# Row maxima taken later on VectorE in two of eight slots, with the short PSUM banks dealt out anew

## What was changed

In slots 0 and 6 of every period, VectorE takes the first maximum immediately ahead of the second one, behind `gated`, `h_f` and, in slot 6, `x1_low`; in the other six slots it stays at the front. The table of PSUM banks has new entries for slots 0, 1, 2 and 7. The amount of work on every engine is the same, and so is TensorE's order of work.

```diff
-BANK_TABLE = {0: {"max0": 2, "max1": 1, "sq": 0},
-              1: {"max0": 0, "max1": 2, "shift1": 1},
-              2: {"max0": 2, "max1": 0, "q": 1, "o": 2},
+BANK_TABLE = {0: {"max0": 2, "max1": 0, "sq": 1},
+              1: {"max0": 2, "max1": 0, "shift1": 1},
+              2: {"max0": 0, "max1": 2, "q": 1, "o": 0},
               3: {"max0": 2, "max1": 1},
               4: {"max0": 0, "max1": 2, "k": 1},
               5: {"max0": 2, "max1": 1, "shift0": 0, "x1": 2},
               6: {"max0": 0, "max1": 1},
-              7: {"max0": 0, "max1": 1, "v": 0}}
+              7: {"max0": 2, "max1": 0, "v": 1}}
...
+MAX_BEHIND = (0, 6)
...
             def slot(n):
-                if st := n.chunk(MAX0):
+                if (st := n.chunk(MAX0)) and n.t % SLOTS not in MAX_BEHIND:
                     take_maximum(n, st, 0)
...
                 if (st := n.once(X1_LOW)) and not late(n):
                     x1_low(n, st)
                 if st := n.chunk(MAX0):
+                    if n.t % SLOTS in MAX_BEHIND:
+                        take_maximum(n, st, 0)
                     take_maximum(n, st, 1)
```

## The computation

```python
qkv = x @ Wqkv + bqkv                      # 16 heads of 16, 4 groups of keys and values
scores = q @ k.T / 16                      # per head, 256 x 256
prob = softmax(scores)                     # needs the maximum of every row of scores
x = layernorm(x + (prob @ v) @ Wout + bout)
gate, up = split(x @ ternary(w_gate_up).T) # 1024 each
h = silu(gate) * up
x = layernorm(x + rms_norm(h) @ ternary(w_proj).T)
```

## The kernel as it stood

| | before |
|---|---|
| measured time, median of 3 | 571.05 us |
| profiled execution, its time | 570.28 us |
| profiled execution, its span | 568.3 us |
| TensorE matmul busy | 524.5 us (92%) |
| VectorE busy | 442.4 us (78%) |
| ScalarE busy | 366.0 us (64%) |
| GpSimd busy | 335.5 us (59%) |
| granted TensorE clock, mean | 0.984 |
| row maxima on VectorE (L834), 256 of them | 174.0 us, 682 ns each |
| `gated` (L903) on VectorE | 410 ns each |
| `h_f` (L910) on VectorE | 421 ns each |
| waits of PE, gate/up (L588) for `h_f` | 9.3 us in 19 waits |

### Its profile

How to read it: one execution, slowest core, us unless ns; L and a number is a source line. 1 busy time by engine, 2 the same in 40 slices (tenths; PEclk the granted TensorE clock), 3 DMA queues, 4 the chain that set the end, 5 groups by cost and what they waited for, 6 DMA issues and landing times.

```text
span 568.3 us, 13548 instructions
## 1 busy us (share of the span) xinstructions
PE 524.5 (92%) x4148; PEld 444.7 (78%) x4148; DVE 442.4 (78%) x1002; ACT 366.0 (64%) x738; POOL 335.5 (59%) x517
## 2 busy tenths in 40 slices
PE   4687999899999999999999999999999999999883
PEld 4677778688888888888888888888888888777772
DVE  6876796868888897878787888888888878775764
ACT  4553765466676777676767667676767675667663
POOL 4566764245556656574756656556556565656764
PEclk9896999999999999999999999999999999999998
DMA  8867163536162626354454535262627062010001
GB/s 227 140 142 123 56 125 76 104 71 110 52 116 60 125 30 145 54 126 73 105 96 100 96 89 107 74 115 63 119 37 155 10 152 48 21 40 1 19 20 37
DMA packets 83379, 49.16 MB, mean 86 GB/s; under 512 B 39680, under 2 KB 83328, under 8 KB 83328
## 3 DMA queue, kind: packets, MB, share of 16 engines
q1 hardware_dynamic: 81584, 48.00, 41.0%
q10 hardware_dynamic: 1744, 0.53, 0.4%
HBM read 33.29 MB, written 14.68 MB: 84 GB/s over the span
## 4 chain that ended last, share of the span: by engine, by line
PE 47%; POOL 19%; issue 15%; DVE 10%; ACT 3%; DMA 3%; SPq 1%; ACTq 1%; POOLq 0%; DVEq 0%
PE ffn_ps L588 12%; PE short_ps L514 8%; PE pv_ps L616 7%; PE short_ps L560 6%; PE exp_ps L569 5%; PE down_ps L601 5%; POOL sq_sum L1015 5%; POOL h_lo L1010 4%; POOL rstd L999 2%; DVE row_max L834 2%; DVE h_f L910 2%; DVE gated L903 2%; POOL attB L403 1%; POOL k_p L1034 1%; DMA q_st<-shift_lo 1%
## 5 line engine op out<-in xcount | busy, mean ns | idle before, releaser
L834 DVE TENSOR_REDUCE row_max<-short_ps 128x2 f32<-128x512 f32 x256 | 174.0, 682 | 60.6 <-PE short_ps L560 60.0
L1010 POOL TENSOR_TENSOR h_lo<-h_f,h_hi 128x256 fp32r<-128x256 f32 x128 | 94.5, 739 | 179.7 <-ACT h_hi L737 179.5
L761 ACT ACTIVATE probs<-exp_ps 128x1024 f32<-128x1024 f32 x128 | 130.7, 1021 | 44.5 <-PE exp_ps L569 43.9
L560 PE MATMUL short_ps<-k_st,q_st 65*128 65x256 f32 x512 | 108.5, 296 | 3.6 <-DVE row_max L834 3.3
L746 ACT ACTIVATE tanh<-ffn_ps 128x256 f32<-128x256 f32 x120 | 45.7, 381 | 96.9 <-PE ffn_ps L588 96.9
L560 PEld LDWEIGHTS short_ps<-k_st,q_st 65*128 65x128 f32 x512 | 88.5, 193 | 15.1 <-issue 2.4
L588 PE MATMUL ffn_ps<-x1T_hi,wguT 128*128 128x256 f32 x480 | 80.8, 291 | 9.9 <-DVE h_f L910 9.3
L569 PE MATMUL exp_ps<-q_st,k_st 67*128 67x512 f32 x256 | 81.6, 400 | 3.3 <-DMA q_st<-shift_lo 3.2
L601 PE MATMUL down_ps<-wpT,h_hi 128*128 128x256 f32 x256 | 79.2, 332 | 3.7 <-POOL h_lo L1010 3.5
L588 PE MATMUL ffn_ps<-x1T_lo,wguT 128*128 128x256 f32 x480 | 78.0, 285 | 0.2 <-DVE x1T_lo L823 0.2
L588 PEld LDWEIGHTS ffn_ps<-x1T_hi,wguT 128*128 128x128 f32 x480 | 65.1, 189 | 16.0 <-issue 10.9
(11 more groups left out here) (104 smaller groups left out, 831.2 us busy)
## 6 DMA issues: line engine op xcount, KB each, us to landing
q_st<-q_dram SPq DMA_DIRECT2D x128, 128.0 KB, 4.1
q_dram<-q_p SPq DMA_DIRECT2D x16, 512.0 KB, 3.0
k_st<-k_dram SPq DMA_DIRECT2D x64, 64.0 KB, 2.3
res<-in_L_attn_x_dram SPq DMA_DIRECT2D x16, 256.0 KB, 2.9
out_dram<-y_out SPq DMA_DIRECT2D x16, 256.0 KB, 2.9
xn<-in_L_attn_x_dram SPq DMA_DIRECT2D x62, 64.0 KB, 2.6
wgu_raw<-in_L_ffn_w_gate_up_dram SPq DMA_DIRECT2D x8, 256.0 KB, 6.4
k_dram<-k_p SPq DMA_DIRECT2D x16, 128.0 KB, 2.6
```

Source lines behind the costliest of these rows:

```text
L560: last = pe.matmul(bank[:, t * S:(t + 1) * S], q_st[0:PAD, st.par, head, t * P:(t + 1) * P], k_st[0:PAD, st.par, st.s % 4, :], start=True, ...
L761: act.activation(probs[:, st.s % 4], exp_ps[:], ACT.Exp).then_inc(exp_done, 1)
L834: dve.tensor_reduce(row_max[:, st.par, head * TT:(head + 1) * TT], short(n, f"max{i}")[:].rearrange("p (t k) -> p t k", t=TT), AX.X, ALU.m ...
L1010: pool.tensor_tensor(h_p[1][:, st.s % 4, :], h_f[:, st.s % 2, :], h_p[0][:, st.s % 4, :].bitcast(F32), ALU.subtract).then_inc(h_lo, 1)
```

## A guess before measuring

TensorE, busy 92% of the span, was taken to bound the steady part. Saving 0.37 us in slot 6 and 0.26 in slot 0, 0.63 a period over about 13 periods, gave 571.05 - 8.2 = 562.9 us (559.0 to 568.0).

## On the chip

Change in run time: -1.7%.

| | before | after |
|---|---|---|
| measured time, median of 5 each | 570.9 us (570.61 to 571.38) | 560.05 us (558.91 to 563.55) |
| ratio to before | | 0.9831, 95% interval 0.9804 to 0.9857 |
| profiled execution, its time | 570.28 us | 563.55 us |
| profiled execution, its span | 568.3 us | 561.6 us |
| waits of PE, gate/up for `h_f` | 9.3 us in 19 | 3.6 us in 7 |

The account below looks back on a forecast made before the run.

Parts of the forecast that it names:

- TensorE bounds; all of the gain is on its path: Steady part: TensorE is busy 92% of the span; moving the maxima gains only by removing its waits, 0.63 us a period.
- 0.37 us in slot 6: Behind slot 6, gate/up's lo half for slot 7 starts earlier: x1T_lo ends near 314.75 instead of 315.12, 0.37 us.
- 0.26 us in slot 0: End of slot 0: gate/up starts 0.26 us late behind h_f; with the 0.69 us maximum moved away, this wait goes.
- 0.63 us a period, 8.2 us over 13 periods: Whole gain on TensorE's path, 0.63 us in each of about 13 periods with both attention and feed-forward, 8.2 us.
- Head and tail stay: Head and tail of the kernel, outside the roughly 13 counted periods: no change in their time.
- Later maxima end before the next product asks for their bank, a microsecond later at least: Slots 6 and 0: late maxima's banks are wanted only by next slot's second or first scores, at least a microsecond later.
- VectorE carries its lateness into slots 1 and 2: Slots 1 and 2: h_f ends after the down products, costing 0.8 us a period, giving 573.3 us; chance of slower 0.07.

## Afterwards

### Why the prediction was right

The cause of the gain: TensorE, which bounds the steady part, stood still ahead of gate/up at the end of slot 6, since `h_f` and `x1T_lo` were made behind a row maximum of 0.65 to 0.69 us on VectorE, and for a shorter time at the end of slot 0. With the maximum behind them this waiting is gone: the time on TensorE from the first gate/up product of a slot to that of the next, called the step here, fell in slot 6 from 3.07 to 3.16 us down to 2.58 to 2.68 us, in slot 0 from 2.92 to 3.11 us down to 2.82 us, and in slot 1 from 3.66 to 3.69 us down to 3.58 us in most periods. With slot 6 alone reordered 13 periods of the steady part took 5.51 us less, with slot 0 alone 2.93 us less, with both 7.72 and 8.46 us less in two executions. With a third slot reordered, in which `h_f` was early anyhow, the time stayed at 559.99 us against 559.84. With the new banks alone nothing changed (ratio 0.9986, 0.9968 to 1.0003). The clock has no part in it: over the 13 periods the granted clock was 1.00, the 2.4 GHz level, before and after.

Point by point, the forecast of 562.9 us (559.0 to 568.0) against 560.05 us measured:

- "TensorE bounds; all of the gain is on its path": right. Its busy time is the same, 524.5 and 524.3 us, while its waits for `h_f` fell from 9.3 to 3.6 us.
- "0.37 us in slot 6": under-sized; it measured 0.49. The term took `x1T_lo` to start when `h_f`'s row ends (near 314.05, 0.68 us long, ending near 314.75). But VectorE starts the next operation before the row of the one before ends: the rows before the change had `h_f` at 314.11 for 0.42 us and `x1T_lo` already at 314.44. So `x1T_lo` ends 3.12 us into the slot instead of 3.61. The Trainium skill, in "Perfetto Trace Analysis", section "DVE / Act Engine Instruction", puts a row's end where memory has acknowledged the last write, while the next operation may begin its prefetch once the one before has finished executing. The trace agrees: start to start is 0.33 us with a row of 0.42.
- "0.26 us in slot 0": right in place, but it is only a part. It goes by the start of the product, 321.64 instead of 321.38; the load of that product's weights waited from 321.26 to 321.63, 0.37 us, and the other 0.11 us shows in the next step, where the four hi products took 0.58 us from start to start of the next half instead of 0.47. Over the periods the step of slot 0 fell by 0.10 to 0.29 us and that of slot 1 by 0.08 to 0.11 us. With slot 0 alone reordered 2.93 / 13 = 0.23 us a period is left of that, since short waits came up in slots 1 and 2 of some periods.
- "0.63 us a period, 8.2 us over 13 periods": the traces have 7.72 and 8.46. The slot 6 term is larger (5.51 us against 13 x 0.37 = 4.8), although only 12 of the 13 periods had the wait (in the last one the step is 2.67 us in the kernel before as well), and the slot 0 term is smaller (2.93 against 13 x 0.26 = 3.4). That the two offset each other is luck.
- "Head and tail stay": not quite. The first period, not in the 13, shrank as well, from 31.28 us to 30.71 in one execution and to 29.83 in another, which lacked the wait for `q_st` that the trace of before has there. The first gate/up itself started anywhere from 98.99 to 102.87 us over the eight traces, the kernel with only new banks earliest, so this is no effect of the change. All that lies outside the 13 periods took 176.7 to 180.0 us in the six traces with a maximum behind, and 177.1 and 179.0 us in the two without, so the traces show no gain there. The medians differed by 10.85 us at first and by 9.4 us when both kernels were run once more (559.84 against 569.26); the first interval ends at 8.2 us (570.9 x (1 - 0.9857)). What of the medians goes beyond the 8.46 us of the 13 periods is not tied to the change.
- "Later maxima end before the next product asks for their bank, a microsecond later at least": right that they do, and this rests on the new table, but the margin is smaller. The late maximum of slot 6 ends at 282.26 and slot 7's second scores load their weights at 282.78 and start at 283.01; that of slot 0 ends at 288.14, 0.7 us before slot 1's first scores usually start (0.95 us into the slot). TensorE computes the exponential's scores between the first and the second scores for the maxima, and not behind both as the description of the kernel has it. With the old table and the new order, the ratio was 0.992 (0.989 to 0.995), and 13 periods were 4.93 us shorter instead of 7.72 or 8.46: slot 7's first scores then wait 0.13 us for the bank of slot 6's late maximum, and slot 1's 0.16 us for the one that `ms` frees. The banks do not make the gain, they keep some 3 us of it.
- "VectorE carries its lateness into slots 1 and 2" was the way to the other side. At that size it did not happen: the view of waits has no wait of TensorE for `h_f` between the first period and the last three in the changed kernel. A trace of it is there: in three of the 13 periods of the first execution, and in one of the second, the hi half at the start of slot 2 took 0.58 us instead of 0.47 or 0.48 and slot 2's step 5.93 or 5.92 us instead of 5.83. At one such place `h_f` ended at 261.80 and its gate/up started at 261.86. With slot 0 alone reordered it is in three periods too, with slot 6 alone in none. What made `h_f` late there was not looked into.

A part of the gain is given back in single periods: the step of slot 1 was 4.15 us once in the first trace, 3.91 and 3.81 us in the second, where 3.58 to 3.69 is usual. The scores then wait for the keys. The changed kernel's timeline:

```profile
285.38 1.82 SPq L447 DMA_DIRECT2D k_st<-k_dram  x4
...
289.36 0.50 PE L563 MATMUL short_ps<-k_st,q_st 65*128 65x256 f32 x2 [0.33 <-DMA k_st<-k_dram]
```

SyncE had issued its last key load 12.6 us after slot 5 started on TensorE (287.20 - 274.60), the same 12.6 us as before (320.16 - 307.57), for it comes in a row of issues that starts in slot 5. TensorE now wants the keys 14.27 us after that start (288.87) instead of 15.12 us (322.69). What had been slack became a wait, up to 0.76 us in the longest slot 1 seen (4.34 where 3.58 is usual). Loading the keys ahead of the next x was not tried.

### What to carry to other kernels

On the engine that feeds the bounding one, put the work that it waits for first, and only in those slots where its row ends behind the bounding engine's last product: the same reordering paid 0.42 to 0.49 us a period in slot 6, 0.23 in slot 0 and nothing in slot 4. When a read is made later, give its PSUM bank to a later writer as well, and count the margin up to the load of the writer's weights, which here comes 0.11 to 0.12 us before an unhindered product: banks that came free 0.13 to 0.18 us too late for that ate over a third of the gain (4.93 us in 13 periods instead of 7.72 to 8.46). Size what follows on VectorE by starts, not by the ends of rows.

### What the runs showed that I had not expected

A wait of TensorE has to be measured at the load of the weights, and not at the product. PEld rows are the loads. The first pair is from the kernel with the new order and the old banks, where slot 7's first scores waited for their bank; the second is the same place of the changed kernel, without a wait:

```profile
343.60 0.30 PEld L563 LDWEIGHTS short_ps<-k_st,q_st 65*128 65x128 f32 x2
343.60 0.50 PE L563 MATMUL short_ps<-k_st,q_st 65*128 65x256 f32 x2
...
371.52 0.31 PEld L563 LDWEIGHTS short_ps<-k_st,q_st 65*128 65x128 f32 x2
371.64 0.40 PE L563 MATMUL short_ps<-k_st,q_st 65*128 65x256 f32 x2
```

And gate/up in the kernel before, at the start of slot 0 without a wait and of slot 1 with one:

```profile
318.44 0.55 PEld L588 LDWEIGHTS ffn_ps<-x1T_hi,wguT 128*128 128x128 f32 x4
318.55 0.64 PE L588 MATMUL ffn_ps<-x1T_hi,wguT 128*128 128x256 f32 x4
...
321.63 0.54 PEld L588 LDWEIGHTS ffn_ps<-x1T_hi,wguT 128*128 128x128 f32 x4 [0.30 <-DVE h_f L910]
```

Without a wait the load runs 0.11 or 0.12 us ahead of its product, beside the product in front. With a wait, load and product start together, and the next product comes 0.22 us behind the first instead of 0.12. So a bank wait that seems to be 0.02 us at the product (0.60 us behind the lo half instead of 0.58) puts what follows 0.13 us later, and four gate/up products of 256 columns that had waited take 0.58 us instead of 0.47 or 0.48. At the load the bank wait is 0.14 us (343.60 instead of 343.46, by the 0.46 us that lie between the lo half and the load in the changed kernel) and costs what it lasts. The granted clock was 1.00 in the steady part, and these are distances between starts, so modelled ends of matmuls do not enter.
